# The second MoE's routing placed ahead of the shared unit's product and of the probabilities' parts

### What is the reference?

```python
x = hidden_states.reshape(-1, Dd)            # layer-normed input, 1024 x 256
shared = jax.nn.silu(x @ shared_gate_w) * (x @ shared_up_w) @ shared_down_w
logits = x @ router_w                        # 1024 x 8
top_val, top_idx = jax.lax.top_k(logits, K)  # K = 2
probs = jnp.zeros_like(logits).at[jnp.arange(T)[:, None], top_idx].set(jax.nn.sigmoid(top_val))
xin = probs.T[:, :, None] * x[None]
gu = jnp.einsum('etd,edf->etf', xin, gate_up_w)
gate, up = jnp.split(gu, 2, axis=-1)
h = jax.nn.silu(gate) * up
expert_out = jnp.einsum('eti,eid->etd', h, down_w)
combined = shared + expert_out.sum(axis=0)
```

### What does the change do?

On VectorE the shared unit's product for the first half (`times_up_shared1(0)`) moves from before the second half's choice to behind the copy of the counts, and `prob_parts(1)` moves from before `place` to behind `fills`. On TensorE `place_half()` (second half's counts and ranks) moves from behind the first piece of the shared unit's product to before it, ahead of the waits on the first half's silu and product, and `table_part1(1)` moves ahead of the down products of tiles 2 and 3. No operation is added or removed.

```diff
--- before.py
+++ after.py
@@ -1481,13 +1481,13 @@
             norm_even(3, 3)
             prob_parts(0)
             turned_lo(3, 1)
-            times_up_shared1(0)
             route1(1)
             v.wait_ge(count_done, 2)
             v.tensor_copy(cnt_row1[:, :], ps[0:NE1, 3, 0:1].to_broadcast([NE1, P])).then_inc(cnt_done, 1)
-            prob_parts(1)
+            times_up_shared1(0)
             place(second_moe)
             fills(second_moe)
+            prob_parts(1)
             v.wait_ge(slot_step, 2 * SLOTS)
             v.wait_ge(prob_step, 2 * PARTS1)
             table1(0)
@@ -1924,11 +1924,11 @@
             pe.wait_ge(sel_done, 3)
             count(second_moe, range(TH))
             ranks_of(second_moe, 0)
+            place_half()
 
             pe.wait_ge(sil_done[2], 1)
             pe.wait_ge(act_done[2], 1)
             part_of_unit(0, 0)
-            place_half()
             part_of_unit(0, 1).then_inc(gate_done[2], 1)
             part_of_unit(2 * P, 0)
             down_shared(1, 0, [0, 1])
@@ -1936,8 +1936,8 @@
             part_of_unit(2 * P, 1).then_inc(gu_done[2], 1)
             pe.wait_ge(slot_step, SLOTS + 1)
             table_part1(0)
+            table_part1(1)
             down_shared(1, 0, [2, 3])
-            table_part1(1)
             items_across(second_moe)
             down_shared(1, 1, range(TH))
```

### What does the profiler show before the change?

How to read it: one execution, slowest core, us unless ns; L and a number is a source line. 1 busy time by engine, 2 the same in 40 slices (tenths; PEclk the granted TensorE clock), 3 DMA queues, 4 the chain that set the end, 5 groups by cost and what they waited for, 6 DMA issues and landing times.

```text
span 369.4 us, 6411 instructions
## 1 busy us (share of the span) xinstructions
PE 320.4 (87%) x1658; PEld 258.3 (70%) x1658; DVE 250.7 (68%) x804; ACT 166.6 (45%) x426; POOL 171.1 (46%) x205
## 2 busy tenths in 40 slices
PE   6898988889998999999699999988599695999910
PEld 5686767777777888888588687876488563887700
DVE  4899885679645665565378877738858687676615
ACT  3645445463055666666344333552167611565300
POOL 4355763200277656537777665703203105746530
PEclk9999999899699999999999999999989969999985
DMA  7998001089948322213322224789791101312247
GB/s 236 410 426 338 4 2 58 0 291 328 285 136 271 98 76 87 84 45 99 103 100 102 86 87 149 255 325 410 259 308 62 58 0 59 112 62 85 77 151 257
DMA packets 24530, 58.92 MB, mean 159 GB/s; under 512 B 3120, under 2 KB 16560, under 8 KB 23216
## 3 DMA queue, kind: packets, MB, share of 16 engines
q1 hardware_dynamic: 18352, 41.73, 31.7%
q0 software_dynamic: 6144, 16.79, 13.5%
HBM read 38.58 MB, written 11.53 MB: 136 GB/s over the span
## 4 chain that ended last, share of the span: by engine, by line
PE 57%; DVE 18%; POOL 6%; DMA 6%; ACT 5%; issue 5%; ACTq 1%; DVEq 0%; POOLq 0%; SPq 0%
PE ps L1773 22%; PE ps L1788 10%; PE ps L1764 4%; DMA y_in<-ye_dram 3%; PE ps L1781 3%; POOL ye_dram L620 2%; PE ps L1519 2%; PE ps L1520 2%; PE ps L1521 2%; PE ps L1739 2%; POOL act_lo L591 2%; PE ps L1853 2%; PE ps L1634 2%; DVE stats L916 2%; PE ps L1550 2%
## 5 line engine op out<-in xcount | busy, mean ns | idle before, releaser
L1773 PE MATMUL ps<-wx,xs 128*128 x408 | 107.3, 386 | 3.6 <-ACT xs L801 2.2
L613 POOL DMA_INDIRECT xg<-hn_dram,row_from x64 | 61.2, 956 | 71.2 <-DVE row_from L1134 26.1
L1773 PEld LDWEIGHTS ps<-wx,xs 128*128 128x128 f32 x408 | 73.1, 192 | 13.8 <-issue 6.5
L620 POOL DMA_INDIRECT ye_dram<-y_pack,row_to x64 | 62.9, 982 | 39.0 <-DVE y_pack L1267 27.1
L1788 PE MATMUL ps<-wx,actT_e 128*128 x204 | 62.0, 386 | 0.0
L1246 DVE COPY actT_e<-ps 128x128 f32<-128x128 f32 x102 | 29.6, 290 | 43.3 <-PE ps L1781 42.5
L1267 DVE SCALAR_TENSOR_TENSOR y_pack<-ps,in_item,y_pack 128x256 f32 x102 | 49.2, 483 | 12.9 <-issue 7.7
L801 ACT ACTIVATE xs<-xgT 128x256 f32 x102 | 42.2, 414 | 13.7 <-issue 3.9
L793 ACT ACTIVATE xgT<-ps 128x256 f32<-128x256 f32 x64 | 24.5, 383 | 48.3 <-PE ps L1764 47.8
L809 ACT ACTIVATE sil_e<-ps 128x128 f32<-128x128 f32 x102 | 28.2, 276 | 37.6 <-PE ps L1773 37.5
L1788 PEld LDWEIGHTS ps<-wx,actT_e 128*128 128x128 f32 x204 | 30.7, 191 | 8.0 <-issue 0.7
(11 more groups left out here) (223 smaller groups left out, 562.2 us busy)
## 6 DMA issues: line engine op xcount, KB each, us to landing
wx<-wx_dram SPq DMA_DIRECT2D x10, 1536.0 KB, 12.9
y_in<-ye_dram SPq DMA_DIRECT2D x8, 768.0 KB, 9.0
y_pack<-zeros SPq DMA_DIRECT2D x1, 3584.0 KB, 15.4
hn_dram<-hn SPq DMA_DIRECT2D x4, 512.0 KB, 2.6
y_pack<-zeros SPq DMA_DIRECT2D x1, 2048.0 KB, 13.6
y_in<-ye_dram SPq DMA_DIRECT2D x4, 512.0 KB, 5.4
y_pack<-zeros SPq DMA_DIRECT2D x1, 1536.0 KB, 7.2
w_raw<-w_dram SPq DMA_DIRECT2D x3, 384.0 KB, 8.2
```

What stands on the lines that cost most here:

```text
L613: pool.indirect_dma_start(out=xg[:, n % NG, :], out_offset=None, in_=hn_dram, in_offset=bass.IndirectOffsetOnAxis(ap=g.row_from[:, c:c + 1 ...
L620: pool.indirect_dma_start(out=g.rows, out_offset=bass.IndirectOffsetOnAxis(ap=g.row_to[:, c:c + 1], axis=0), in_=g.y_pack[:, D * c:D * c + ...
L1773: mm = pe.matmul(ps[:, 2 + n % 2, 0:2 * P], xs[:, n % 2, P * c:P * c + P], g.wx[:, bass.ds(at + 2 * P * c, 2 * P)], start=(c == 0), stop=( ...
```

### What were the times without the change?

| what | value |
|---|---|
| time, median of 3 runs | 370.39 us (369.17 to 371.28) |
| the profiled execution's own time | 371.24 us |
| its span in the trace | 369.4 us |
| mean granted TensorE clock | 0.95 of full |
| busy: TensorE / VectorE / ScalarE / GpSimd | 87% / 68% / 45% / 46% |
| chain that ended last | TensorE 57%, VectorE 18%, GpSimd 6%, DMA 6%, ScalarE 5% |

### What was expected?

VectorE's chain from the second half's logits to the row numbers was taken as the bound, with gathers, items and tail in series. Tables 1.7 us earlier move all behind them as much: 370.39 us becomes 368.7, range 366.9 to 370.8.

### Did it help?

Change in run time: -0.89%.

| | before | after |
|---|---|---|
| time, median | 371.25 us (22 runs, 368.85 to 374.79) | 367.87 us (22 runs, 365.44 to 371.92) |
| ratio, 95% interval | 1 | 0.9911 (0.9887 to 0.9934) |
| profiled execution: span | 369.4 us | 365.4 us |
| mean granted clock of that execution | 0.950 | 0.958 |

The change saves 3.4 us, 0.9%. The forecast of 368.7 us had the direction and its range held the time, but its sum had half the saving: 1.7 us, counted from the 370.39 us of three runs, where 22 runs of the kernel before have 371.25 us.

What follows compares the result with a forecast made beforehand.

Steps and rivals of the forecast that it cites:

- The choice starts early: VectorE, second half's choice: waits behind the unit's product for ScalarE's table load and silu; can start about 2.5 us earlier.
- Placing and tables: VectorE after the ranks: placing starts near 296.15 us instead of 299.94, the tables at 300.25 instead of 301.96, 1.7 us saved.
- The parts fill the wait no more: VectorE's wait for the ranks: the product (0.7 us) lies mostly inside; the parts (2.08 us) now stand behind placing and fills.
- TensorE hides: TensorE after the ranks: first sums for the items come near 301.3 us, before VectorE needs them at about 302.8.
- The way to end slower: Second low stretch grows to 6.2 us, items cost 1.6 us more, table products trail VectorE by 1.4 us: about 372.3 us.
- The clock at the items' start: TensorE as the items begin: the clock falls again, 3.0 us at 0.50, expected once more, perhaps displaced.
- The level: Whole kernel: 368.7 us, counted from 370.39 us of three runs; faster by over 0.5% 0.45, within 0.40, slower 0.15.

### Why was the prediction right in direction and half right in size?

**What made the kernel faster.** The change took 3.4 us off (371.25 to 367.87 us). The main cause is the shorter chain on VectorE from the second half's logits to the row numbers, 11.48 us instead of 13.32, 1.84 us saved, all of which reaches the gathers. With the choice first it took 11.2 to 11.5 us in all four traces, with the unit's product first, and the parts where they were, 13.3 to 13.9 us in three. Of the gathers, the first was issued at 304.10 us instead of 307.17, of which 1.23 us is a head start from chance in code that is the same. The second cause, less firmly shown, is TensorE's clock as the items begin: 1.00 instead of 0.50 for 3.0 us, 1.20 us saved between row numbers and the load of the results in the two traces. Together 3.04 us, within the measured interval of 2.5 to 4.2 us (ratio 0.9887 to 0.9934).

**The choice starts early (right).** The forecast said that the choice's first maximum waited for the shared unit's product, and that for ScalarE's table load and silu, and that the choice could start 2.5 us earlier. It starts 0.23 us behind the logits instead of 2.84. With the probabilities' parts put back ahead of placing and the rest of the change kept, the kernel took 368.29 us against 371.29, ratio 0.9927 (0.9892 to 0.9962), so the gain shows without the move of the parts.

**Placing and tables (right, slightly undersized).** It said that placing (ranks turned into places) starts 3.39 us behind the logits, and the tables 1.7 us earlier in all. Placing started after 3.05 us and the tables 1.85 us earlier. Most of the 0.34 us is the count's: before, its matmuls stood behind three at low clock for the unit's gate and up products, and VectorE waited 0.63 us for them; after, 0.33 us. The parts then took 0.2 us more than their 2.08, with a gap of their own before the tables.

**The parts fill the wait no more (right).** It said that the probabilities' parts had filled VectorE's wait for the ranks, and that the product would lie in it instead. With only the parts moved behind the fills, VectorE idled 0.78 us for the ranks and the row numbers came 1.18 us later. In the full change the product ends 0.13 us before the next operation starts. So the move of the parts itself earns nothing that these runs show.

**TensorE hides (right).** It said that TensorE's sums for the items come before VectorE needs them. They came at 300.49 us, and VectorE used them at 301.44. The second half's table products ended at 302.20, before VectorE read them at 302.40; but from the first table to the row numbers it took 4.12 us before and 4.13 after, so their move ahead of the down products gained nothing in these traces.

**The way to end slower (didn't come).** It feared a second low stretch as long as the first, 1.6 us more, and table products that hold VectorE up by 1.4 us. Neither is in the changed kernel's trace. A wait of the second kind was seen in the old order, where in one execution with filler VectorE waited 0.47 us for them.

**The clock at the items' start (wrong).** The step that failed is that the clock would fall again as the items begin ("I expect that once more"): 3.0 us at half clock were put into both kernels, and so cancelled in the sum. In the changed kernel's trace the clock stayed at 1.00, and the same four matmuls took 1.13 us instead of 2.07. Whether this counts over many runs was tried with filler matmuls that do no work, sized to TensorE's gaps: in the old order they alone brought 372.17 to 369.99 us, ratio 0.9942 (0.9912 to 0.9972), with the mean granted clock up from 0.943 to 0.950, the value that the changed kernel has without them; in the changed kernel they gained nothing (367.99 us). That TensorE's idle time there costs the old order something is shown. That it is all the clock at the items' start isn't: 2.2 us is more than the 1.2 us of the low stretch. With such filler in both orders 2.0 us were left between the kernels by the medians, 0.7 by the ratios; with more filler than fits, 2.3 and 2.6. So the split of the 3.4 us into about 2 for the chain and about 1.4 for the clock is the best reading, not a settled one.

**The level (luck).** The forecast ended only 0.8 us above the 367.87 us because it was counted from the 370.39 us of three runs, 0.9 us under the median of 22. From 371.25 us the same sum would give 369.6 us, 1.7 too high: the saving was half of the measured one. It gave 0.45 to the outcome that came, faster by over 0.5%.

**What stays open** is how often the clock falls in each order, and which part of the order matters. TensorE's gap ahead of the last down products shrank from 1.33 to 0.78 us, and with the parts put back ahead of placing it was 0.64 us, with no fall in either trace; but with the old order of TensorE and a gap of 1.45 us one execution had no fall either. The first low stretch, during the routing, varied too. It lasted about 7 us in both kernels, over 9 us in the old order with fitting filler, and only some 3 us in the changed order with it (stretches of the kernel before, then of the changed one, both with fitting filler):

```profile
294.00:303.00 9.00, 6.66 (x26) 4.93 (x27) 6.42 (x45) 2.28 (x4) 0.00 (x0) 0.50 0.00 0
```

```profile
295.40:298.40 3.00, 3.00 (x12) 2.34 (x12) 2.68 (x22) 0.00 (x0) 0.00 (x0) 0.50 0.00 0
```

So the mean granted clock of an execution doesn't stand for the items' start alone.

The Trainium skill, "TensorE: Matmul & The Clock Gate", section "What's actually happening", says of the first matmuls of a kernel that the number that run at the low clock differs from run to run of the same kernel. The traces show such a difference in the middle of a kernel: the stretch from 65 to 74 us, the same code in both kernels, ran at 0.81 in one and at 1.00 in the other.

### What carries over to other kernels?

Before a serial chain of small operations, look for one whose input comes from a slow neighbour (here a silu behind a 1.28 us table load) and put it where the chain waits for something else anyway. One such operation was enough for this wait; with neither it nor the parts there, VectorE idled 0.78 us. After such a shift the gaps of TensorE change as well, so a low-clock stretch seen in one trace before shouldn't be taken over as a constant: price it as a term of its own (here 1.2 us) with a chance. When filler matmuls are tried as a test, measure their own length against the gap first, as they can cost as much as they give.

### What did the runs show of the hardware?

In the kernel before, TensorE had matmuls from 307.38 to 309.35 us, was idle until 311.24 and had two pairs of 0.44 us behind that; then the granted clock was 0.50 from 312.6 to 315.6 us. In the same kernel with filler in those gaps it was 1.00, but so it was in one execution with such gaps and no filler. An fp32 filler matmul of 128 x 128 costs two records of 0.12 us each at full clock, 28 records in 3.29 us.

Identical code upstream of the change differed by 1.23 us between the two traces, more than half of what the chain gained. Between 65 and 74 us, where the difference begins, the granted clock was 0.81 and 1.00.
